# Pair 0 of an audio tower goes sequence by sequence, and one table orders each engine

## The chip, the cores and the metric

The kernel runs on the 8 cores of one Trainium2 chip. The batch of 64 sequences is split into 8 per core, and no core talks to another. The time is that of the slowest core, in microseconds of the device; a profile shows one execution of the slowest core, here core 4. PE is the matrix engine, DVE the vector engine, ACT the scalar engine, POOL the general one.

## The reference

Each sequence has 375 steps of 64 features. A token stage (four dense layers with tanh and a 15-tap convolution of stride 2) makes 188 tokens of it. Then come four residual stages, each behind a layer norm:

```
h = tok(x)                                   # 375 x 64 -> 188 x 64
h = h + attn0(norm(h))                       # 32 heads of width 2, causal, rms norm on q and k
h = h + experts(norm(h))                     # 16 experts, 64 -> 128 -> 64, best 2 by a gate, norm inside
h = h + attn1(norm(h))                       # 8 heads of width 8, norm on q and k;
                                             # of 188 scores a row keeps its best 56
h = h + ffn(norm(h))                         # 64 -> 256 -> 64, for the best 93 tokens by a router
```

In attn1 the 56 best scores of every row (188 rows x 8 heads x 64 sequences) have to be found. The router's choice needs the rank of every token's weight among the 188 of its sequence.

## The kernel before

A core treats its 8 sequences as 4 pairs; a tile mostly holds both sequences of a pair side by side (188 + 188 = 376 columns, or 94 partitions of four token groups). A pair passes through: token stage (tok), attention 0 in 16 steps of two heads (its matmuls L630 to L658, the exponentials on ACT), a "middle" (normalising y0, projection, h1 with its norm, the gate's logits and weights), 16 experts (two matmuls up L725, L726, ACT copies L1201 and L1203, the product on POOL L1512, the matmul down L738), the moe norm (mixed, L1891), keys and queries of attention 1 (L771) and their norm (norm_heads, L1918), scores in 8 chunks of 3 tiles of 188 columns, then values, and the "back" (projection, norm, router, ffn).

DVE finds the best 56 of a row as 7 rounds of 8: the first maximum of a chunk is three MAX8 (L1953), which wait for ACT's copy of the scores (L1251); then `topk` (L1958) alternates MATCH_REPLACE8 (L1973) and MAX8 (L1968) on a tile. These 1248 instructions are called picks here. When a chunk is picked, ACT exponentiates what remains (L1266), POOL takes the difference (L1521) and PE multiplies by the values. `choose` (L2039) ranks the router's weights of one pair in 13 DVE instructions: eight comparisons (L2050, L2052), an addition, a sum (L2058), the decision, and two steps that put the ffn's result into the output. It needs the router's weights that PE spreads over partitions (L910, L914).

Everything is written as one in-order stream per engine. On DVE, `middle(i)` and `beside(i)` (L2005, L2017) run the stages of pair i and the first maxima of pair i - 1 in the order of DVE_ORDER and DVE_BESIDE; between any two steps `fill()` puts in as many picks of earlier chunks as the next number of FILLS says. The other engines have similar loops with their own tables (MIDDLE_ORDER, UNKEPT_AT, VALUES_AT and so on), with special cases for the first pair. All `choose` calls stand behind the last pick:

```
for i in range(PAIRS):
    middle(i)
    beside(i)
...
for _ in picks:
    pass
choices = chain(*(choose(i) for i in range(PAIRS)))
```

Of the kernel before, what the change touches and what calls it, by code (L numbers as in the profile page):

```python
# [85 lines left out]

class Stages:
# [16 lines left out]
def ln_steps(x):  # L104
# [27 lines left out]
              + ["lg"] + [f"gm{t}" for t in range(4)] + [f"gi{t}" for t in range(4)]  # L132
              + ["gif", "gd", "e1", "e2", "g1p", "p1", "p2", "e1p", "e2p", "G", "G1", "Gr", "G2", "Gr2", "G3"])
# [5 lines left out]
PE_REST = ["moeT", "hn2T", "qk1"] + [f"kqT{f}" for f in range(4)]  # L139
ACT_REST = ["moec", "hn2Tc"] + [f"kqTc{f}" for f in range(4)]  # L140
# [23 lines left out]
POOL_KEEP = ["h2k"]  # L164

# [34 lines left out]
FILLS = [  # L200
    [],
# [1969 lines left out]
```

## Time and profile before

| what | value |
|---|---|
| median of 3 runs, us | 746.73 (746.59 to 748.69) |
| profiled execution, us | 748.5 |
| its span on core 4, us | 747.0 |
| spans of the 8 cores, us | 741.7 to 747.0 |
| DVE busy | 602.4 us, 81% |
| PE busy | 463.7 us, 62% |
| ACT busy | 369.7 us, 49% |
| POOL busy | 173.1 us, 23% |

The span runs from the first to the last instruction of the core; the execution's own time is a little longer. Busy shares are means over the whole span, and the program has stages with different limits, so the rows below are given by stage: what DVE does in each stretch, when its first maximum and its last pick run, and what it waits for.

### The profile page before, as it was taken

What the parts mean: (1) busy time and instruction counts of PE and PEld (TensorE: products, weight loads), DVE (VectorE), ACT (ScalarE), POOL (GpSimd) and SP (SyncE); (2) the same over time, 40 slices, a digit from 0 to 9 for tenths busy, and PEclk for the clock granted to TensorE, in tenths of its full rate; (3) what the DMA queues carried; (4) which work ended last, traced back from release to release, by engine and by line L of the source; (5) the groups of instructions that cost most, each with busy time, mean ns of one, the idle gap of its engine ahead of it and who ended that gap; (6) DMA issues with size and microseconds to landing.
All of it is one profiled execution on the core that took longest, in us unless ns stands there. A gap on an engine that the chain in (4) does not pass through costs nothing.

```text
span 747.0 us, 14453 instructions; the slowest of 8 cores (741.7 to 747.0 us)
## 1 busy us (share of the span) xinstructions
PE 463.7 (62%) x3608; PEld 271.3 (36%) x3608; DVE 602.4 (81%) x2849; ACT 369.7 (49%) x843; POOL 173.1 (23%) x195
## 2 busy tenths in 40 slices
PE   3449848897447896645598965379533444853243
PEld 1326534344334344434344543134222222532121
DVE  6550441456599999989999999899999999999767
ACT  2134546646766464676566765565514740431111
POOL 4000022541202454320242230145222100021200
PEclk9966967969557998855599985579555555555555
DMA  6000000000000000000000000000000000000000
GB/s 196 11 1 1 2 1 1 1 2 3 0 2 2 0 3 2 1 1 2 1 2 1 3 3 0 1 2 1 1 1 1 1 1 0 1 1 1 0 5 16
DMA packets 1758, 5.17 MB, mean 7 GB/s; under 512 B 162, under 2 KB 1038, under 8 KB 1548
## 3 DMA queue, kind: packets, MB, share of 16 engines
q1 hardware_dynamic: 1676, 4.25, 1.8%
q8 instruction: 30, 0.49, 0.3%
q14 instruction: 52, 0.43, 0.2%
HBM read 3.86 MB, written 0.39 MB: 6 GB/s over the span
## 4 chain that ended last, share of the span: by engine, by line
DVE 37%; PE 25%; issue 20%; ACT 10%; POOL 5%; DVEq 1%; DMA 1%; ACTq 0%; POOLq 0%; SPq 0%
DVE w_s L1973 9%; DVE m L1968 6%; PE ps_s L725 4%; PE ps_s L630 2%; PE ps_y L738 2%; DVE m L1953 2%; PE ps_y L654 2%; DVE lnt L1704 2%; PE ps_s L639 1%; PE ps_v L859 1%; ACT w_s L1266 1%; POOL e_s L1521 1%; DVE lnt L1707 1%; ACT w_s L1251 1%; DVE lnt L1701 1%
## 5 line engine op out<-in xcount | busy, mean ns | idle before, releaser
L1973 DVE MATCH_REPLACE8 w_s<-m,w_s 128x188 f32<-128x188 f32 x672 | 222.4, 343 | 0.0
L1968 DVE MAX8 m<-w_s 128x8 f32<-128x188 f32 x576 | 173.0, 348 | 0.2 <-issue 0.2
L1521 POOL TENSOR_TENSOR e_s<-e_s,w_s 128x564 f32<-128x564 f32 x32 | 44.1, 1380 | 250.4 <-ACT w_s L1266 250.4
L1512 POOL TENSOR_TENSOR hp<-hrg 128x376 f32<-128x376 f32 x64 | 63.0, 995 | 104.7 <-ACT hrg L1203 104.3
L847 PE MATMUL ps_u<-pack_tok,e_s 128*128 128x128 f32 x64 | 25.1, 393 | 95.0 <-POOL e_s L1521 60.8
L1165 ACT ACTIVATE e<-ps_s 128x752 f32<-128x752 f32 x64 | 51.0, 797 | 39.6 <-PE ps_y L658 32.2
L725 PE MATMUL ps_s<-hn1T,pack_up 128*128 128x376 f32 x128 | 59.9, 553 | 8.1 <-ACT w_s L1251 8.1
L1274 ACT COPY pt<-ps_u 128x380 f32<-128x380 f32 x64 | 30.2, 472 | 59.7 <-PE ps_u L849 59.3
L1266 ACT ACTIVATE w_s<-w_s,nmax 128x188 f32<-128x188 f32 x96 | 36.4, 445 | 42.6 <-DVE w_s L1973 42.5
L1973 DVE MATCH_VALUE_LOAD w_s<-m,w_s 128x8 f32 x672 | 56.4, 84 | 0.2 <-issue 0.2
L1201 ACT ACTIVATE hrg<-ps_s,pack_down 128x376 f32<-128x376 f32 x64 | 37.1, 579 | 34.8 <-PE ps_s L726 33.5
L859 PE MATMUL ps_v<-pt,vp 128*32 128x188 f32 (+2 forms) x384 | 40.9, 372 | 17.0 <-ACT pt L1274 16.9
L847 PEld LDWEIGHTS ps_u<-pack_tok,e_s 128*128 128x128 f32 x64 | 9.4, 146 | 108.9 <-issue 107.8
L630 PE MATMUL ps_s<-hidden_keys,ident_b 128*128 128x496 bf16 x128 | 43.1, 423 | 0.9 <-DVE kT L413 0.8
L859 PEld LDWEIGHTS ps_v<-pt,vp 128*32 128x32 f32 x384 | 32.5, 148 | 30.2 <-issue 27.3
L1259 ACT ACTIVATE e_s<-w_s,nmax 128x188 f32<-128x188 f32 x96 | 36.3, 446 | 13.1 <-DVE nmax L1956 12.8
L1953 DVE MAX8 m<-w_s 128x8 f32<-128x188 f32 x96 | 27.7, 344 | 16.0 <-ACT w_s L1251 15.3
L654 PE MATMUL ps_y<-e,vp 128*32 128x188 f32 x512 | 37.9, 372 | 4.2 <-ACT e L1166 4.2
L725 PEld LDWEIGHTS ps_s<-hn1T,pack_up 128*128 128x128 f32 x128 | 23.4, 212 | 23.4 <-issue 20.9
L639 PEld LDWEIGHTS ps_s<-qT,kT 15*128 15x128 bf16 x512 | 19.8, 99 | 31.6 <-issue 31.4
L738 PE MATMUL ps_y<-hp,pack_down 128*64 128x376 f32 x128 | 27.9, 513 | 4.1 <-POOL hp L1512 4.1
L1203 ACT COPY hrg<-ps_s 128x376 f32<-128x376 f32 x64 | 30.2, 471 | 0.0
(298 smaller groups left out, 1016.1 us busy)
## 6 DMA issues: line engine op xcount, KB each, us to landing
pack_up<-in_up SPq DMA_DIRECT2D x1, 1160.5 KB, 12.1
x_in<-in_x SPq DMA_DIRECT2D x4, 187.5 KB
pack_attn<-in_attn SPq DMA_DIRECT2D x1, 666.5 KB, 9.5
pack_down<-in_down SPq DMA_DIRECT2D x1, 585.5 KB, 13.1
out<-x_in SPq DMA_DIRECT2D x4, 94.0 KB
pack_tok<-in_tok SPq DMA_DIRECT2D x1, 322.0 KB, 4.5
pack_taps<-in_taps SPq DMA_DIRECT2D x1, 275.4 KB
hsum<-in_rows SPq DMA_DIRECT2D x1, 2.5 KB
```

The source lines that it names most:

```text
L630: pe.matmul(ps_s[n % 2][:, b, 0:2 * UNIT], ident_b[:], hidden_keys[:].unsqueeze(1).broadcast_to([P, 2, UNIT]), start=True, stop=False, ski ...
L654: pe.matmul(ps_y[32 * c:32 * c + 32, T * u:T * u + T], vp0[0][:, u, w], e0[:, n % 2, c, 0:T], start=(m == 0), stop=False, skip_group_check ...
L725: pe.matmul(bank(e % 2)[:, 0:2 * T], w1e[:, e, :], hn1T_room[:], start=True, stop=True)
L738: pe.matmul(ps_y[r:r + D, 0:2 * T], w2e[:, e, :], hp[:, e % RING, :], start=(e == 1), stop=(e >= E - 2), skip_group_check=True).then_inc(* ...
L859: last = pe.matmul(ps_v[32 * g:32 * g + 32, T * u + n0:T * u + n1], vp1[m][:, u, 32 * h:32 * h + 32], pt[m][:, at:at + n1 - n0], start=(j ...
L1165: act.activation(dst[:, :, :, 0:T], src[:, :, :, 0:T], ACT.Exp)
L1266: last = act.activation(w_s[:, k, t, :], w_s[:, k, t, :], ACT.Exp, bias=nmax[:, k, t:t + 1])
L1512: pool.tensor_tensor(hp[:, e % RING, :], hr[:, e % RING, :], hg[:, e % RING, :], ALU.mult).then_inc(*pool_f.step(f"hp{e}"))
L1521: pool.tensor_tensor(e_s[:, k], e_s[:, k], w_s[:, k], ALU.subtract).then_inc(*pool_t.step(f"kept{k}"))
L1953: dve.max(m8[:, k, t, :], w_s[:, k, t, :]).then_inc(*dve_s.step(f"m{k}t{t}"))
L1968: dve.max(m8[:, k, t, :], w_s[:, k, t, :]).then_inc(*dve_t.step(f"k{k}r{r}m{t}"))
L1973: dve.match_replace(w_s[:, k, t, :], m8[:, k, t, :], w_s[:, k, t, :], NEG)\
```

## The change

Stages get an index n instead of a pair: n = 0 and 1 are the two sequences of pair 0 by themselves, n = 2, 3, 4 are pairs 1, 2 and 3 as before. For n < 2 a stage works on half the tile: 188 columns instead of 376 for an expert, two token groups instead of four for a norm. The sequences of pair 0 have PSUM banks of their own: their middle, moe and key chain goes through ps_u (`chain_bank`), and their heads and scores through ps_v and ps_x joined to ps_vx, one chunk at a time. Their first-max chunks 0 to 3 belong to sequence 0, 4 to 7 to sequence 1, so the first four need sequence 0 alone. Some small operations of the gate are merged (gm and gi have one step each).

The loops over middle and beside go. Each engine runs one string table, PE_ORDER, ACT_ORDER, POOL_ORDER, DVE_ORDER, whose tokens name stage, index and step; FILLS becomes one list for the whole program. In DVE_ORDER the choices of pairs 0, 1 and 2 stand before the last picks; that of pair 3 stays behind them. DVE executes 352 instructions before the first maximum (275 before), as a half-width stage has as many instructions as a full one, and 1895 from there on (1886 before).

```diff
+def places(n):
+    if n < 2:
+        return [(2 * n + t, t, n) for t in range(2)]
+    return [(2 * t + u, t, u) for t in range(2) for u in range(2)]
+def columns(n):
+    return slice(T * n, T * n + T) if n < 2 else slice(0, 2 * T)
...
+DVE_ORDER = """
+nt:1 yn:0 ro:1 sc:1 h1:0 lg:0 G:0 yn:1 h1:1 nt:2 lg:1 G:1 mx:0 ro:2 nh:0 mx:1 fq:0 sc:2 nh:1 max:0.0 fq:1 max:0.1
...
-DVE_ORDER = ["yn", "m0", "m1", "h1", "lg", "m2", "m3", "G", "m4", "m5", "m6", "m7"]
-DVE_BESIDE = ["ba", "bn", "nt", "ro", "mx", "nh", "sc"]
...
-                    pe.matmul(bank(e % 2)[:, 0:2 * T], w1e[:, e, :], hn1T_room[:], start=True, stop=True)
+                    pe.matmul(bank(e % 2)[:, c], w1e[:, e, :], hn1T_room[:, c], start=True, stop=True)
...
+            def first_heads_T(n):
+                pe.wait_ge(*dve_p1.of("q1_3", n))
+                pe.wait_ge(*act_p1.of("k1_3", n))
...
+            for what, at, k in in_order(DVE_ORDER):
+                fill()
+                if what == "rest":
+                    for _ in picks:
+                        pass
+                elif what in alone:
+                    alone[what](at)
+                else:
+                    stages[what](at, k)
```

In the tokens, nt, ro and sc are the norm, roots and scaling of a pair's tokens for attention 0; yn, h1, lg and G its normalised result, residual with norm, gate logits and gate weights; mx the moe norm; nh the norm of attention 1's heads; fq the split of the scaled queries into bf16 terms; max:i.k the first maximum of chunk k; ba and bn the back; ch the choice.

On DVE around the first maximum (L1953 before, L1947 after), the rows before are these; ps_x of L1813 is attention 0 of pair 1:

```order
L1813 RECIPROCAL rec<-ps_x 94x128
L1815 TENSOR_TENSOR yn<-ps_x,rec 94x256
L1953 MAX m<-w_s 128x8 x3
L1956 TENSOR_SCALAR nmax<-m 128x3
L1953 MAX m<-w_s 128x8 x3
L1956 TENSOR_SCALAR nmax<-m 128x3
L1828 TENSOR_TENSOR h<-ps_x,h_1 94x256
L1714 BN_STATS stats<-h 94x6 x4
L1973 MATCH_REPLACE w_s<-m,w_s 128x188
```

and the changed program has these; e_s holds the heads of sequence 1:

```order
L1941 TENSOR_TENSOR e_s<-e_s,n 94x2x128
L1947 MAX m<-w_s 128x8 x3
L1950 TENSOR_SCALAR nmax<-m 128x3
L1764 TENSOR_TENSOR e_s<-e_s,gam 94x128
L1767 TENSOR_TENSOR e_s<-e_s,bet 94x128
L581 CAST z<-e_s 94x16x24
L1777 TENSOR_TENSOR e_s<-e_s,z 94x128
L581 CAST z<-e_s 94x16x2x8
L1967 MATCH_REPLACE w_s<-m,w_s 128x188
```

The normalisation of pair 1's attention has moved behind the first maximum, and the split of sequence 1's queries stands between the first and the second.

On PE, the key projection of attention 1 (L771 before, L912 after) with the transposes in front of it (L794, L952) stood late among the attention steps of pair 1:

```order
L654 MATMUL ps_y<-e,vp 32x188 x4
L658 MATMUL ps_y<-e,vp 32x60 x4
L794 MATMUL ps_x<-pack_tok,hn 128x94 x2
L630 MATMUL ps_s<-hidden_keys,ident_b 128x496 x2
L639 MATMUL ps_s<-qT,kT 128x188 x4
L639 MATMUL ps_s<-qT,kT 128x60 x4
L654 MATMUL ps_y<-e,vp 32x188 x4
L658 MATMUL ps_y<-e,vp 32x60 x4
L771 MATMUL ps_x<-pack_attn,hn2T 94x256 x2
```

and now stands, for sequence 0, right behind the last expert of sequence 1 (L851 up, L868 down):

```order
L851 MATMUL ps_s<-hn1T,pack_up 128x188
L852 MATMUL ps_s<-gT,pick 128x188
L868 MATMUL ps_y<-hp,pack_down 64x188 x2
L739 MATMUL ps_s<-hidden_keys,ident_b 128x496 x2
L748 MATMUL ps_s<-qT,kT 128x188 x4
L748 MATMUL ps_s<-qT,kT 128x60 x4
L868 MATMUL ps_y<-hp,pack_down 64x188 x2
L739 MATMUL ps_s<-hidden_keys,ident_b 128x496 x2
L748 MATMUL ps_s<-qT,kT 128x188 x4
L748 MATMUL ps_s<-qT,kT 128x60 x4
L952 MATMUL ps_u<-pack_tok,hn 64x94 x2
L912 MATMUL ps_u<-pack_attn,hn2T 94x128 x2
```

Between the last expert and the projection there are two attention steps of pair 1 in place of ten.

On DVE, the first choice (L2050, L2052 before; L2015, L2017 after) stood behind the last pick:

```order
L1968 MAX m<-w_s 128x8 x3
L1973 MATCH_REPLACE w_s<-m,w_s 128x188 x3
L2050 TENSOR_SCALAR hrg<-ps_s 94x188
L2052 SCALAR_TENSOR_TENSOR hrg<-ps_s,zq 94x188
L2050 TENSOR_SCALAR hrg<-ps_s 94x188
```

and now follows the first maximum of pair 3's last chunk (L1947), with some 290 picks still to come:

```order
L1967 MATCH_REPLACE w_s<-m,w_s 128x188 x2
L1947 MAX m<-w_s 128x8 x3
L1967 MATCH_REPLACE w_s<-m,w_s 128x188
L1950 TENSOR_SCALAR nmax<-m 128x3
L1962 MAX m<-w_s 128x8 x3
L2015 TENSOR_SCALAR hrg<-ps_s 94x188
L2017 SCALAR_TENSOR_TENSOR hrg<-ps_s,zq 94x188
L2015 TENSOR_SCALAR hrg<-ps_s 94x188
```

Three of the four choices, 39 instructions, have gone from behind the last pick to before it.

## Rows read from the trace of the kernel before

**Rows 1.** The page: the span, and section 1, busy us (share of span) xinstructions.

```profile
span 747.0 us, 14453 instructions; the slowest of 8 cores (741.7 to 747.0 us)
...
PE 463.7 (62%) x3608; PEld 271.3 (36%) x3608; DVE 602.4 (81%) x2849; ACT 369.7 (49%) x843; POOL 173.1 (23%) x195
```

**Rows 2.** Busy time by stage: stretch, length, then PE, PEld, DVE, ACT, POOL.

```profile
196.00:300.00 104.00, 72.34 (x573) 41.35 (x572) 100.77 (x507) 63.36 (x154) 32.64 (x39) 0.75 0.01 1
300.00:704.00 404.00, 237.24 (x1733) 141.07 (x1731) 387.42 (x1988) 207.43 (x495) 90.82 (x88) 0.64 0.00 1
704.00:747.00 43.00, 17.56 (x62) 9.11 (x62) 27.13 (x78) 7.13 (x14) 2.40 (x4) 0.50 0.03 9
```

**Rows 3.** Timeline of DVE, lead-in: start, us, operation, [idle before, releaser].

```profile
154.77 0.42 DVE L1896 TENSOR_TENSOR yn<-hn,ps_x 94x256 f32<-94x256 f32 x1 [4.71 <-PE ps_x L761]
...
162.55 0.60 DVE L1714 BATCH_NORM_STATS2 stats<-h 94x6 f32<-94x64 f32 x4
...
166.98 0.42 DVE L1916 TENSOR_TENSOR hn<-cen,lnt 94x256 f32<-94x256 f32 x1
...
172.80 0.75 DVE L1922 TENSOR_TENSOR qk<-ps_x,pack_attn 94x256 f32<-94x256 f32 x2 [5.40 <-PE ps_x L771]
...
181.26 0.42 DVE L1798 TENSOR_TENSOR hrg<-hrg,gam 94x256 f32<-94x256 f32 x1
...
185.71 0.68 DVE L1757 TENSOR_TENSOR qk<-qk,qk0s 94x512 f32<-94x512 f32 x1
...
188.49 0.28 DVE L1769 TENSOR_SCALAR negc<-rx,room 94x128 f32<-94x128 f32 x1
...
195.78 0.87 DVE L1953 MAX8 m<-w_s 128x8 f32<-128x188 f32 x3 [5.21 <-ACT w_s L1251]
...
198.64 0.87 DVE L1953 MAX8 m<-w_s 128x8 f32<-128x188 f32 x3 [1.72 <-ACT w_s L1251]
```

**Rows 4.** Timeline of PE: pair 0's first and last expert, pair 3's router spread.

```profile
117.55 1.00 PE L725 MATMUL ps_s<-hn1T,pack_up 128*128 128x376 f32 x1
...
151.04 0.85 PE L738 MATMUL ps_y<-hp,pack_down 128*64 128x376 f32 x4 [2.30 <-POOL hp L1512]
...
729.98 1.33 PE L914 MATMUL ps_s<-ones,x_in 1*94 1x1 f32 x8
```

**Rows 5.** Timeline of DVE, tail: last pick, choices.

```profile
703.89 0.35 DVE L1973 MATCH_REPLACE8 w_s<-m,w_s 128x188 f32<-128x188 f32 x1
...
724.86 0.41 DVE L2050 TENSOR_SCALAR hrg<-ps_s 94x188 f32<-94x188 f32 x1
...
736.99 0.41 DVE L2050 TENSOR_SCALAR hrg<-ps_s 94x188 f32<-94x188 f32 x1
...
742.71 0.42 DVE L2069 TENSOR_TENSOR x_in<-x_in,hsum 94x256 f32<-94x256 f32 x1
```

**Rows 6.** Timeline of DVE before the experts and beside them.

```profile
98.18 0.42 DVE L1828 TENSOR_TENSOR h<-ps_x,h 94x256 f32<-94x256 f32 x1 [2.28 <-PE ps_x L687]
...
133.83 0.60 DVE L1714 BATCH_NORM_STATS2 stats<-h 94x6 f32<-94x64 f32 x4 [18.17 <-ACT h L1081]
...
137.89 0.98 DVE L1704 TENSOR_TENSOR lnt<-lnt 94x4 f32<-94x4 f32 x1
...
142.81 0.42 DVE L1740 TENSOR_TENSOR hn<-cen,lnt 94x256 f32<-94x256 f32 x1
```

**Rows 7.** Groups by form from 60 to 196 us: busy us, mean ns of one.

```profile
L1203 ACT COPY hrg<-ps_s 128x376 f32<-128x376 f32 x16 | 7.5, 470 | 0.0
...
L1086 ACT COPY hn0T<-ps_x 128x188 f32<-128x188 f32 x2 | 0.6, 317 | 1.6 <-PE ps_x L794 1.6
...
L1767 DVE TENSOR_TENSOR rx<-qk0s 94x128 f32<-94x128 f32 x2 | 0.6, 288 | 0.2
...
L1512 POOL TENSOR_TENSOR hp<-hrg 128x376 f32<-128x376 f32 x16 | 15.8, 1000 | 29.5 <-ACT hrg L1203 29.4
```

**Rows 8.** Waits of DVE over the whole span: us, times, longest.

```profile
DVE m L1953 <- ACT w_s L1251: 15.3, 13, 5.2
```

More of the change, by code:

```diff
@@ L97, in of, with parsed, in_order @@
         return self.stage[name].of(name, i)
+def parsed(token):
+    what, _, at = token.partition(":")
+    at, _, k = at.partition(".")
+    return what, int(at or 0), int(k or 0)
+def in_order(tokens):
+    return [parsed(token) for token in tokens.split()]
 def newton(x):
@@ new lines, in moe_T, with turned_hn2, queries_keys1 @@
+                last.then_inc(*pe_f.step("moeT"))
+            def turned_hn2(n):
+                pe.wait_ge(*dve_f.of("hn2", n))
+                to_features(hn2, chain_bank(n), n).then_inc(*pe_f.step("hn2T"))
+            def queries_keys1(n):
+                pe.wait_ge(*act_f.of("hn2Tc", n))
+                rows = slice(D * n, D * n + D) if n < 2 else slice(0, P)
+                w = P if n < 2 else 2 * P
+                for t in range(2):
+                    o = chain_bank(n)[0:TP, w * t:w * t + w].rearrange("p (k c) -> p k c", k=2)
+                    last = pe.matmul(o, hn2T[rows, TP * t:TP * t + TP], w_qkv1[rows, 0:2, rows], start=True, stop=True)
+                last.then_inc(*pe_f.step("qk1"))
@@ L1028, in _ @@
[L1028 to L1041 removed]
+            attended = [attention0(i) for i in range(PAIRS)]
@@ new lines, in _ @@
+            mixed = [experts(n) for n in range(PAIRS + 1)]
+            stages = {"a": lambda i, k: attended[i](k), "x": lambda n, k: mixed[n](k), "rows": rows0, "tok": first,
+                      "score": scores1, "val": values1, "ffz0": lambda i, _: back_ffz(i, 0), "ffz1": lambda i, _: back_ffz(i, 1)}
+            alone = {"y0T": y0T, "yn0T": yn0T, "proj0": proj0, "hn1T": turned_hn1, "gate": gate, "gT": turned_gates,
+                     "moeT": moe_T, "hn2T": turned_hn2, "qk1": queries_keys1, "fheads": first_heads_T, "heads": heads_T,
+                     "v0": first_v0, "v1": v1, "y1T": back_y1T, "yn1T": back_yn1T, "proj1": back_proj1, "h3T": back_h3T,
+                     "route": back_route, "spread": spread, "ffo": back_ffo, "ffT": back_ffT}
@@ L1043, in _ @@
+            for what, at, k in in_order(PE_ORDER):
+                if what in alone:
+                    alone[what](at)
+                else:
+                    stages[what](at, k)
         @block.scalar
@@ L1431, in _ @@
-            for n in range(36):
-                back(PAIRS - 1, n)
+            stages = {"a": attended, "x": expert, "rows": rows0, "parts": parts0, "tok": first, "keys1": first_keys1,
+                      "parts1": parts1, "score": scores1, "exps": exps1, "un": unkept1, "val": values1,
+                      "gelu0": lambda i, _: back_gelu(i, 0), "gelu1": lambda i, _: back_gelu(i, 1)}
+            alone = {"y0T": y0c, "yn0T": yn0Tc, "hn1T": hn1Tc, "gexp": gexp, "gT": gTc, "moec": moec, "hn2T": hn2Tc,
+                     "fheads": first_heads_T, "heads": heads_T, "v0": first_v0, "v1": v1, "y1T": back_y1,
+                     "yn1T": back_yn1T, "h3T": back_h3T, "route": back_route, "ffo": back_ffo, "ffT": back_ffT}
@@ L1434, in _ @@
+            for what, at, k in in_order(ACT_ORDER):
+                if what in alone:
+                    alone[what](at)
+                else:
+                    stages[what](at, k)
         @block.gpsimd
@@ L1621, in _ @@
+            alone = {"sq": squares, "f1": first_parts, "f2": second_parts, "h1b": shifted_h1, "fgains": first_gains1,
+                     "gains": gains1, "keep": keep, "order": order_tokens}
+            for what, at, k in in_order(POOL_ORDER):
+                if what in alone:
+                    alone[what](at)
+                else:
+                    stages[what](at, k)
         @block.vector
@@ L1709, in rounds, with centre @@
                     dve.wait_ge(*steps.of(f"{tag}_n{r}c", i))
-            def centre(src, tag, i, steps, between=None):
-                for n in range(4):
+            def centre(src, tag, i, steps, between=None, rows=slice(0, 4)):
+                for n in range(rows.start, rows.stop):
                     last = dve.bn_stats(stats[:, n, :], src[:, n, :])
@@ L1717, in centre @@
                 dve.wait_ge(*steps.of(f"{tag}_st", i))
-                for n in range(4):
+                for n in range(rows.start, rows.stop):
                     last = dve.bn_aggr(mv[:, n, :], stats[:, n, :])
@@ new lines, in projected @@
+            def projected(n):
+                rows = own(n)
+                width = D * len(places(n))
+                dve.wait_ge(*pe_f.of("proj0", n))
+                dve.tensor_tensor(h1[:, rows].rearrange("p n c -> p (n c)"), chain_bank(n)[0:TP, 0:width],
+                                  h0[pair_of(n) % 2][:, rows].rearrange("p n c -> p (n c)"), ALU.add).then_inc(*dve_f.step("h1"))
+                fill()
+                dve.wait_ge(*dve_f.of("h1", n))
+                centre(h1, "c", n, dve_f, rows=rows)
+                dve.tensor_tensor(hn1[:, rows], cen[:, rows], over(lnt[:, 4, rows]), ALU.mult).then_inc(*dve_f.step("hn1"))
@@ L2077, in _ @@
[L2077 to L2088 removed]
+            due[0] = iter(FILLS)
+            choices = [choose(i) for i in range(PAIRS)]
+            stages = {"max": first_max, "ch": lambda i, _: next(choices[i])}
```

1165 lines of the change are left out of this document (527 added, 638 removed), and 33 rows, old and new, of tables (FILLS, MIDDLE_ORDER).

## The prediction, made before the changed kernel was run

> **What bounds the kernel now.** I read the page first: DVE is busy 602.4 of 747.0 us, PE 463.7 [rows 1]. Busy time by stage comes next: from 196 to 300 us DVE works 100.8 of 104 us, from 300 to 704 us 387.4 of 404, from 704 to the end 27.1 of 43 [rows 2]. So the program has three parts: a lead-in until the first maximum of pair 0 can be taken, a long stretch in which DVE is hardly ever free, and a tail. Then the timeline of DVE gives their borders: the first maximum (L1953) starts at 195.78 [rows 3], the last pick (L1973) at 703.89 and ends at 704.24 [rows 5]. Span = 195.8 (lead-in) + 508.4 (full stretch) + 42.8 (tail) = 747.0. In the lead-in DVE waits for others, so what counts there is the chain of pair 0; in the full stretch each microsecond of added DVE work is a microsecond of time; in the tail it is the chain behind the last pick. The change touches all three.
>
> The profiled execution took 748.5, 1.5 more than its span; the median of the runs is 746.73, 1.8 less than that. I sum spans and take 0.3 off for the median.
>
> **Lead-in: two half chains in place of one.** Before, both sequences of pair 0 go in step: the residual sum h1 starts at 98.18 [rows 6], the first expert at 117.55, the last down-projection at 151.04 [rows 4]. From there it is one serial chain: moe norm from 154.77 until 167.4, 5.40 us for the transposes and the key projection, head norm 172.80 to 181.2, the split of the queries 181.26 to 185.7, scaling of pair 1 until 188.8, then the normalisation of pair 1's attention and 5.21 us of waiting until the copied scores are there at 195.78 [rows 3]. That is 44.7 us behind the last expert.
>
> Now sequence 0 runs ahead. Its h1 need not wait for sequence 1's attention, only for DVE's roots and scaling of pair 1 in front of it; I take 92 for 98.18. Half-size chain and gate save some 2 to 3 us more, so its experts start at about 109 (8.7 earlier). A half-width copy on ACT takes 317 ns where the full one takes 470 [rows 7], two thirds. So 16 half experts cost ACT about two thirds of 33.5 us (151.04 - 117.55), that is 22, with the token work of pair 1 still between: until 131, and sequence 1's own middle, which shares ACT, holds its experts until about 135. Those then run with little between them: POOL's product of a full expert takes 1000 ns [rows 7], two thirds of it 0.67, 16 of them 10.7; start, drain (the wait before the last down-projection is 2.30 [rows 4]) and the last pieces of token work add 4.3: 15. The last expert ends at 150, no more than a microsecond from now; bounds 146 (no sharing on ACT) and 157 (halves as dear as wholes for a third of them).
>
> Behind it only the rest of sequence 1 is left, while sequence 0's norm is done earlier. Serial on DVE: transposes and projection 3.7 (5.40 less what half widths and one attention step fewer ahead save), head norm of sequence 0 6.1 (8.4 for both), moe norm of sequence 1 10.3 (12.6 for both), split 2.8 (4.4), scaling of pair 1 3.0, head norm of sequence 1 6.1, and 1 of waiting for the scores, which the last two cover nearly. The halves come from the form rows: 94x128 costs 0.29 [rows 7] where 94x256 costs 0.42 [rows 3], and the many small steps of a norm cost the same at any width. Sum 33.0. First maximum at 150 + 33 = 183.0, against 195.78: 12.8 earlier. Bounds 178 and 190 from those of the experts, with the last wait at 0 or 2.
>
> **Full stretch: more work moves in.** By the orders of the two programs, DVE executes nine more instructions from the first maximum on (1895 for 1886, choices included): the query split of sequence 1, 2.8 us, now stands behind the first maximum, and the reciprocal and product of pair 1's attention, which stood between the scaling (over at 188.77) and the wait (195.78 - 5.21 = 190.57), at most 1.8, I take 1.4: +4.2. The choices of pairs 0, 1 and 2, 13 instructions each, stood behind the last pick; now they stand among the picks, where about 290 are left to do. One choice takes 6.14 us (736.99 to 743.13 [rows 5]). With picks between its dependent steps the gaps shrink, so 5.9: +17.7, bounds 17.0 and 18.4. Nothing hides these, as DVE is the engine that is never free here.
>
> Waiting: of 15.3 us of maxima waiting for ACT's copies [rows 8] 5.21 lie at the border, the other 10.1 inside. The 1.72 at 198.64 [rows 3] goes because the split fills it; of the other 8.4 I let a fifth go, as every maximum now has its own number of picks ahead: -3.5. Bounds: -10.1, or +6 if the experts of pair 1, which start no earlier than pair 0's chain lets PE and ACT go, don't keep up.
>
> **Tail.** Before, the tail's last 18.3 us on DVE are three choices back to back, 724.86 to 743.13, though the last thing pair 3 needs, the spread of its router values on PE, ends at 731.31 (729.98 + 1.33 [rows 4]). After, only choice 3 is left: 731.4 + 6.1 = 737.5, and the output ends 3.9 behind (747.0 - 743.13): 741.4. The tail becomes 37.2, 5.6 shorter. Bounds -5.6 and -7, if the router is also reached earlier.
>
> **Sum.** 183.0 + 508.4 + 4.2 + 17.7 - 3.5 + 37.2 = 747.0: the 12.8 and the 5.6 are spent on 21.9 of added work less 3.5 of waiting. Median 746.7: no change. The likeliest case's own range, from the small terms, is 742 to 752.
>
> A rule speaks against the half chains. The row first: the norm of pair 1's tokens takes 9.4 us (133.83 to 143.2) while POOL makes expert products of 1000 ns, and a 94x4 operation in it lasts 0.98 [rows 6, 7]; the same fifteen steps of the norm that ends the lead-in's moe stage take 4.9 (162.55 to 167.4 [rows 3]), with other work on POOL. The Trainium skill, "SBUF — State Buffer", section "SBUF: two separate sides", says that DVE and GpSimd share one pair of ports, that the first to start holds it for its whole instruction and the other waits. The trace agrees in kind (0.98 against 1000 ns). By that rule all the small steps of sequence 1's h1 norm and of sequence 0's moe norm, which now fall among POOL's expert products, are slowed; by the row alone only some are.
>
> **Rivals.**
> 1. Faster, 739: the lead-in runs at the good bounds. For it: on this core PE is idle for long stretches before 122, and sequence 0's token work now goes into them; if sequence 0's experts start at 105 instead of 109 (-4) and the other waits inside the stretch go down to 3.2 (another 3.4), the time is 746.7 - 7.4 = 739.3. Against it: ACT carries both chains between 105 and 135.
> 2. Slower, 756: sequence 1's middle is held up by POOL. The place is DVE between 115 and 135. A norm that takes 4.9 elsewhere takes 9.4 beside expert products; if both norms of that stretch pay 4.5, the first maximum is 9.0 later, at 192.0: 746.7 + 9.0 = 755.7. It decides against the kernel from about 2.3 us of such delay on. For it: the long operations of [rows 6]. Against it: a half-width product on POOL is shorter, so each blocked step waits less.
> 3. Slower, 754: the early start is given back. Picks of pair 0 begin 13 us earlier, but pair 1's scores still need its experts; if DVE runs dry in front of them for about 7 us, the time is 746.7 + 7 = 754. For it: ACT and PE are what DVE waits for now. Against it: 312 picks of pair 0 and the middle of pair 1 fill some 130 us.
> 4. The tables don't do what they say: the first maximum stays at 195 since sequence 0's head norm waits for sequence 1. Then 759; the order of PE speaks against it, and I give it next to nothing.
>
> **How the numbers follow.** Likeliest case 0.47, of which 0.12 lies below 744.5, 0.24 within and 0.11 above 749.0 (0.3% is 2.2 us, about what a measurement of this kernel can tell from no change). Rival 1 0.27, rival 2 0.12, rival 3 0.11, rival 4 0.03. Faster 0.12 + 0.27 = 0.39; slower 0.11 + 0.12 + 0.11 + 0.03 = 0.37; the same 0.24. The range 736 to 757 leaves out the outer parts of the rivals, some 0.18.
>
> **What would show it.** The first maximum between 178 and 190; choices 0 to 2 ahead of the last pick at about 5.9 each; first maximum to last pick 508.4 + 18.4 = 526.8; 37 us from the last pick to the end; one pair of head norms at about 6.1 each. A wait of DVE over 3 us between the maxima of pair 0 and those of pair 1 means rival 3; small operations of 0.5 us between 115 and 135 mean rival 2. I am wrong if the stretch between first maximum and last pick is not longer than before, or if the lead-in shrinks by less than 6 or more than 18.

## The result, and the profile after

The changed kernel takes 735.77 us (median of 4 runs, 734.89 to 738.4), the kernel before 747.54 in the same job (4 runs, 746.59 to 748.69): a ratio of 0.9848, 95% interval 0.9817 to 0.9879. It is 1.5% faster. The forecast was no change, 746.7; the measured time lies 11 us below it and 0.2 us below the low end of the range.

The profiled execution took 738.4, with a span of 736.9 on core 5. Over the eight cores the span is 730.3 in the mean, and was 744.0 in the kernel before. The page of the changed kernel, span and busy times, answers to [rows 1]:

```profile
span 736.9 us, 15026 instructions; the slowest of 8 cores (727.4 to 736.9 us)
...
PE 474.9 (64%) x3707; PEld 281.0 (38%) x3707; DVE 605.8 (82%) x2935; ACT 377.5 (51%) x887; POOL 176.9 (24%) x216
```

DVE has 3.4 us more to do than before and the span is 10.1 us shorter: more of the span is used. The timeline of DVE at the end of the lead-in, in the changed kernel, answers to [rows 3] (start, us, operation, [idle before, releaser]):

```profile
153.83 0.48 DVE L1911 TENSOR_TENSOR qk<-ps_u,pack_attn 94x128 f32<-94x128 f32 x2 [5.22 <-PE ps_u L912]
...
161.32 0.28 DVE L1877 TENSOR_TENSOR yn<-hn,ps_u 94x128 f32<-94x128 f32 x1
...
171.38 0.28 DVE L1764 TENSOR_TENSOR e_s<-e_s,gam 94x128 f32<-94x128 f32 x1
...
173.94 0.68 DVE L1723 TENSOR_TENSOR qk<-qk,qk0s 94x512 f32<-94x512 f32 x1
...
177.13 0.48 DVE L1911 TENSOR_TENSOR qk<-ps_u,pack_attn 94x128 f32<-94x128 f32 x2 [0.41 <-PE ps_u L912]
...
183.34 0.86 DVE L1947 MAX8 m<-w_s 128x8 f32<-128x188 f32 x3
```

The first maximum starts at 183.34 instead of 195.78, and the wait of 5.21 in front of it is gone. On PE, the first expert matmul of sequence 0 and the last down-projection of sequence 1, which answer to [rows 4]:

```profile
102.53 0.97 PE L851 MATMUL ps_s<-hn1T,pack_up 128*128 128x188 f32 x2 [0.55 <-ACT gT L1285]
...
149.97 0.54 PE L868 MATMUL ps_y<-hp,pack_down 128*64 128x188 f32 x4
```

And the timeline of DVE in the tail of the changed kernel, which answers to [rows 5]:

```profile
698.55 0.34 DVE L1967 MATCH_REPLACE8 w_s<-m,w_s 128x188 f32<-128x188 f32 x1
708.35 0.35 DVE L1784 RECIPROCAL rec<-ps_u 94x32 f32<-94x32 f32 x1 [9.46 <-PE ps_u L968]
...
713.70 0.42 DVE L1981 TENSOR_TENSOR h<-ps_u,h2k 94x256 f32<-94x256 f32 x1 [4.48 <-PE ps_u L1061]
...
726.41 0.41 DVE L2015 TENSOR_SCALAR hrg<-ps_s 94x188 f32<-94x188 f32 x1 [6.81 <-PE ps_s L1083]
...
732.57 0.42 DVE L2034 TENSOR_TENSOR x_in<-x_in,hsum 94x256 f32<-94x256 f32 x1
```

The last pick ends at 698.89, and the span runs 38.0 us on: DVE waits three times for PE, 20.75 us in all, and then does one choice. So the three parts are 183.3 + 515.6 + 38.0 = 736.9; before they were 195.8 + 508.4 + 42.8 = 747.0. The gain of the lead-in is 12.4, that of the tail 4.8; forecast were 12.8 and 5.6. What was missed lies in the full stretch, which grew by 7.1 us and not by 18.4.

Busy time of DVE from the first maximum to the last pick, first in the kernel before (length, then PE, PEld, DVE, ACT, POOL, the granted clock of PE, and DMA):

```profile
195.78:704.24 508.46, 309.76 (x2304) 182.55 (x2304) 488.65 (x2493) 271.01 (x648) 123.46 (x127) 0.66 0.00 1
```

and in the changed kernel:

```profile
183.34:698.90 515.56, 321.62 (x2462) 188.30 (x2460) 498.98 (x2542) 281.44 (x667) 127.97 (x136) 0.66 0.01 2
```

49 more instructions (39 of the choices; the page counts an instruction of two parts twice) and only 10.3 us more busy time, although the choices alone were to bring 17.7. Adding up the whole timeline of DVE in that stretch, from the start of each instruction to the start of the next, I get this table (my own sums; idle is the waits named in the timeline):

| us | before, core 4 | after, core 5 |
|---|---|---|
| picks | 367.3 | 366.8 |
| first maxima | 25.4 | 25.1 |
| choices 0 to 2 | 0 | 16.0 |
| all other work | 97.9 | 92.8 |
| idle | 17.5 | 14.5 |

The other work holds 2.9 us that moved in (the rest of the query split 2.2, reciprocal and product of pair 1's attention 0.7). Without them 89.9 are left of 97.9: operations that the change does not touch became 8.0 us cheaper. It is no matter of the two cores chosen: over the eight cores of each run the other work is 98.3 in the mean before (97.2 to 99.1) and 92.8 after (92.5 to 93.1), the idle time 16.3 and 12.8.

Which ones fell most is seen in the groups by form in that stretch (busy us, mean ns of one). The kernel before:

```profile
L1704 DVE TENSOR_TENSOR lnt<-lnt 94x4 f32<-94x4 f32 x39 | 12.8, 327 | 0.0
L1764 DVE TENSOR_TENSOR qk0s<-qk 94x256 f32<-94x256 f32 x1 | 2.6, 2629 | 0.1
L1912 DVE TENSOR_TENSOR h<-yn,h 94x256 f32<-94x256 f32 x3 | 2.5, 828 | 0.0
L1871 DVE TENSOR_TENSOR ge<-ge,gs 94x64 f32<-94x64 f32 x6 | 2.4, 416 | 0.0
```

The changed kernel, the same four operations in its order of lines:

```profile
L1665 DVE TENSOR_TENSOR lnt<-lnt 94x4 f32<-94x4 f32 x39 | 9.8, 251 | 0.0
...
L1894 DVE TENSOR_TENSOR h<-yn,h 94x256 f32<-94x256 f32 x3 | 1.2, 415 | 0.0
L1851 DVE TENSOR_TENSOR ge<-ge,gs 94x64 f32<-94x64 f32 x6 | 1.2, 218 | 0.0
...
L1730 DVE TENSOR_TENSOR qk0s<-qk 94x256 f32<-94x256 f32 x1 | 0.4, 422 | 0.1
```

Same form, same count, and together 20.3 us before and 12.6 after. Others rose: the two TENSOR_SCALAR groups on lnt from 6.7 to 9.6 together, nmax from 5.1 to 6.2. What made one long before is told by the timelines of DVE and of POOL in the kernel before, laid side by side. DVE:

```profile
280.11 1.64 DVE L1912 TENSOR_TENSOR h<-yn,h 94x256 f32<-94x256 f32 x1
281.68 0.34 DVE L1968 MAX8 m<-w_s 128x8 f32<-128x188 f32 x1
...
309.02 2.63 DVE L1764 TENSOR_TENSOR qk0s<-qk 94x256 f32<-94x256 f32 x1
```

POOL:

```profile
280.09 1.38 POOL L1521 TENSOR_TENSOR e_s<-e_s,w_s 128x564 f32<-128x564 f32 x1 [0.83 <-ACT w_s L1266]
281.44 0.58 POOL L1473 TENSOR_SCALAR qk0s<-qk0s 94x256 f32<-94x256 f32 x1
...
308.51 1.52 POOL L1548 TENSOR_TENSOR hrg<-hrg,bet 94x512 f32<-94x512 f32 x1
310.00 1.37 POOL L1521 TENSOR_TENSOR e_s<-e_s,w_s 128x564 f32<-128x564 f32 x1
```

The sum h starts 0.02 us behind POOL's kept subtraction (L1521, what is left of the scores of a chunk) and ends 0.28 behind that one's end, at 1.64 us instead of 0.42. The operation at 309.02 outlasts two instructions of POOL. To add this up, I take each instruction of the other work in the stretch against the shortest of its operation and shape in the same run, and put what is over to the instruction of POOL that ran when it started (my own sums). That is 33.8 us before and 25.6 after, 8.2 less, which is the whole of the 8.0. In the kernel before, 11.3 of it lie beside the kept subtraction, with 11 instructions that lost 0.1 us or more; in the changed kernel 3.8, with 6. Beside the expert products it is 12.2 and 11.4, beside other work of POOL 5.7 and 6.2, beside none 4.6 and 4.2. Over the eight cores the part beside the kept subtraction is 11.1 to 11.8 before and 3.2 to 4.3 after. So the new order happens to keep those two apart. (Expectations below give 8.8 and 1.7, or 2.5, for this part; by this working it is 11.3 and 3.8.) Whether the cheaper operations are also where the time came from is what the experiments ask.

### The profile page after: what moved, and what is told of

Its sections match the earlier page's. It is cut to its first block, busy times and chain, and to the rows that moved or that the text cites. A ratio compares the mean times of both kernels' runs of the same rounds, so it can differ in the third digit from the quotient of the medians.

```text
span 736.9 us, 15026 instructions; the slowest of 8 cores (727.4 to 736.9 us)
## 1 busy us (share of the span) xinstructions
PE 474.9 (64%) x3707; PEld 281.0 (38%) x3707; DVE 605.8 (82%) x2935; ACT 377.5 (51%) x887; POOL 176.9 (24%) x216
## 4 chain that ended last, share of the span: by engine, by line
PE 32%; DVE 30%; issue 20%; ACT 11%; POOL 4%; DVEq 1%; DMA 1%; POOLq 0%; ACTq 0%; SPq 0%
DVE w_s L1967 9%; DVE m L1962 6%; PE ps_s L851 5%; PE ps_y L868 3%; PE ps_s L739 3%; PE ps_y L767 2%; PE ps_s L748 2%; POOL hp L1516 1%; ACT e_s L1356 1%; PE ps_vx L1027 1%; DVE m L1947 1%; ACT w_s L1348 1%; PE ps_s L852 1%; POOL e_s L1521 1%; ACT w_s L1363 1%
## 5 line engine op out<-in xcount | busy, mean ns | idle before, releaser
L1521 POOL TENSOR_TENSOR e_s<-e_s,w_s 128x564 f32<-128x564 f32 x32 | 44.6, 1395 | 268.9 <-ACT w_s L1363 268.9
L1013 PE MATMUL ps_u<-pack_tok,e_s 128*128 128x128 f32 x64 | 25.1, 393 | 111.5 <-POOL e_s L1521 97.2
L1516 POOL TENSOR_TENSOR hp<-hrg 128x376 f32<-128x376 f32 (+1 forms) x80 | 65.9, 838 | 62.4 <-ACT hrg L1296 52.2
L851 PE MATMUL ps_s<-hn1T,pack_up 128*128 128x376 f32 (+1 forms) x160 | 65.5, 500 | 2.2 <-ACT gT L1285 1.2
L1294 ACT ACTIVATE hrg<-ps_s,pack_down 128x376 f32<-128x376 f32 (+1 forms) x80 | 41.4, 517 | 29.5 <-PE ps_s L852 27.3
L1967 DVE MATCH_VALUE_LOAD w_s<-m,w_s 128x8 f32 x672 | 54.3, 81 | 0.5 <-DVE m L1962 0.2
L1027 PE MATMUL ps_vx<-pt,vp 128*32 128x188 f32 (+2 forms) x384 | 40.6, 370 | 12.7 <-ACT pt L1371 12.7
L1027 PEld LDWEIGHTS ps_vx<-pt,vp 128*32 128x32 f32 x384 | 32.4, 147 | 25.2 <-issue 22.3
L851 PEld LDWEIGHTS ps_s<-hn1T,pack_up 128*128 128x128 f32 x160 | 28.9, 218 | 21.5 <-issue 19.7
L767 PE MATMUL ps_y<-e,vp 128*32 128x188 f32 x448 | 33.7, 378 | 2.1 <-ACT e L1259 2.1
L868 PE MATMUL ps_y<-hp,pack_down 128*64 128x376 f32 (+1 forms) x160 | 30.2, 454 | 6.1 <-POOL hp L1516 5.8
L1296 ACT COPY hrg<-ps_s 128x376 f32<-128x376 f32 (+1 forms) x80 | 32.7, 409 | 0.0
L1947 DVE MAX8 m<-w_s 128x8 f32<-128x188 f32 x96 | 27.6, 343 | 2.7 <-ACT w_s L1348 2.3
## 6 DMA issues: line engine op xcount, KB each, us to landing
pack_up<-in_up SPq DMA_DIRECT2D x1, 1160.5 KB, 12.2
```

Source lines behind the costliest of these rows:

```text
L767: pe.matmul(o[32 * c:32 * c + 32, T * u:T * u + T], vp0[0][:, u, w], e0[:, n % 2, c, 0:T], start=(m == 0), stop=False, skip_group_check=True)
L851: pe.matmul(bank(e % 2)[:, c], w1e[:, e, :], hn1T_room[:, c], start=True, stop=True)
L868: pe.matmul(ps_y[r:r + D, c], w2e[:, e, :], hp[:, e % RING, c], start=(e == 1), stop=(e >= E - 2), skip_group_check=True).then_inc(*pe_f.s ...
L1027: last = pe.matmul(ps_v[32 * g:32 * g + 32, T * u + n0:T * u + n1], vp1[m][:, u, 32 * h:32 * h + 32], pt[m][:, at:at + n1 - n0], start=(j ...
L1516: pool.tensor_tensor(hp[:, e % RING, c], hr[:, e % RING, c], hg[:, e % RING, c], ALU.mult).then_inc(*pool_f.step(f"hp{e}"))
L1521: pool.tensor_tensor(e_s[:, k], e_s[:, k], w_s[:, k], ALU.subtract).then_inc(*pool_t.step(f"kept{k}"))
```

## Experiments

Theory: DVE is the sum of the stretch, and the three added choices are paid in full (16 us); the start of the heads of sequence 0 ahead of the rest brings the lead-in; the 8 us come from small operations that no longer collide with POOL. Rival: the chain of a pair through PE, ACT and POOL sets the pace of the stretch, and what DVE saves turns into waits.

**Choices behind the last pick again.** The changed kernel, with the choices 0 to 2 in the waits of the tail. FILLS is adapted, so that the picks that stood between the choices stand ahead of ba:2 and bn:2:

```diff
 max:3.5 max:3.6 max:3.7
-ch:0.0 ... ch:0.12 ba:2 ch:1.0 ... bn:2 ch:1.10 ... ch:2.12 ba:3 bn:3 ch:3.0 ... ch:3.12 rest:0
+ba:2 bn:2 rest:0 ch:0.0 ... ch:1.7 ba:3 ch:1.8 ... bn:3 ch:2.0 ... ch:2.12 ch:3.0 ... ch:3.12
```

> The changed kernel with the choices of pairs 0 to 2 behind the last pick again, put into the three waits of the tail (9.5, 4.5 and 6.8 us). Theory: DVE is the limit between first maximum and last pick, so the 16.0 us that the trace gives for the three choices there, and the 1.4 that they wait, come off in full: that stretch 515.6 - 17.3 = 498.3; the tail grows from 38.0 to 38 to 40, as its 20.8 us of waits hold the 18.4 us of choices; time 717 to 722. By the prediction's own terms (17.7 off, 5.6 of tail back) 723.7. Rival: the choices stand in waits that DVE would have anyway, so nothing comes off and the time stays at 735 to 737.

Measured: 719.91 us (717.7 to 721.41), ratio to before 0.9637 (0.9609 to 0.9666). From the first maximum to the last pick, its core 1 shows 482.85 us of busy DVE in 499.07:

```profile
182.10:681.17 499.07, 322.12 (x2462) 188.81 (x2460) 482.85 (x2504) 280.15 (x667) 127.86 (x136) 0.66 0.01 1
```

The stretch lost 16.5 us, and the tail stayed at 38.0. Its timeline of DVE shows why:

```profile
690.62 0.35 DVE L1784 RECIPROCAL rec<-ps_u 94x32 f32<-94x32 f32 x1 [0.79 <-PE ps_u L968]
...
695.62 0.42 DVE L1981 TENSOR_TENSOR h<-ps_u,h2k 94x256 f32<-94x256 f32 x1 [0.85 <-PE ps_u L1061]
...
708.69 0.41 DVE L2015 TENSOR_SCALAR hrg<-ps_s 94x188 f32<-94x188 f32 x1 [0.75 <-PE ps_s L1083]
```

These are the three waits of 9.46, 4.48 and 6.81 of the changed kernel; the three choices stand in them (the first and most of the second's comparisons ahead of 690.62, the second's end behind it, the third ahead of 708.69). So the choices cost their whole length where the table put them and nothing in the tail. The kernel before had its choices in the tail too, the first in the waits and the other three behind everything; the changed kernel took three from there into the one stretch that has no room.

**Heads of sequence 0 behind those of sequence 1.** PE's token of the first split heads is moved one step back, and it waits for sequence 1's norm:

```diff
-fheads:0 qk1:1 a:1.10 score:0.0
+qk1:1 fheads:0 a:1.10 score:0.0
...
+                    pe.wait_ge(*dve_f.of("g_norm", 1))
```

> The changed kernel in which the head transposes of sequence 0 wait until the head norm of sequence 1 is done, so that the early start of pair 0's scores is lost. Theory: every microsecond until the first maximum is one of time; that maximum comes 6 to 9 us later (190 to 192 for 183.3), DVE idles in front of it and the time is 742 to 745. Rival: the early start is given back later, since pair 1's work sets the pace: 735 to 738.

Measured: 742.52 (741.89 to 743.02), ratio 0.9946 (0.9926 to 0.9965), 6.7 us more than the changed kernel. On its core 0 the wait in front of the first maximum is back, with 5.21 in [rows 3]:

```profile
187.31 0.87 DVE L1948 MAX8 m<-w_s 128x8 f32<-128x188 f32 x3 [6.67 <-ACT w_s L1349]
```

The first maximum was expected at 190 to 192; on the slowest core it came 4.0 us later than in the changed kernel, and the time is as expected all the same. The stretch behind it is as long as on the changed kernel's slowest core (515.9). Over the 8 cores the first maximum lies at 183.2 to 187.3, in the changed kernel at 176.9 to 183.3, in the mean 5.8 later; the stretch is 1.5 longer in the mean, the span 7.4. So what moves the first maximum moves the end by at least as much, and some 6 us of the lead-in hang on this one overlap.

**POOL in pieces, in the changed kernel.** Expert products of pairs 1 to 3 in two halves, kept subtractions in three parts, so that an operation of DVE that hits one waits less (the subtraction is shown):

```diff
-                pool.tensor_tensor(e_s[:, k], e_s[:, k], w_s[:, k], ALU.subtract).then_inc(...)
+                for t in range(3):
+                    last = pool.tensor_tensor(e_s[:, k, t], e_s[:, k, t], w_s[:, k, t], ALU.subtract)
+                last.then_inc(...)
```

> The changed kernel with POOL's long operations cut: expert products of pairs 1 to 3 in two halves of 188 columns, the subtraction behind the picks in three parts of 188. Theory: small DVE operations are held until POOL's running instruction ends (operations beside expert products last 12.4 us in all over their shortest form, beside the subtraction 2.5); with pieces of 0.6 us where it was 1.0 and 1.4 that is about halved: 6 to 8 us off, 728 to 730. Rival: the number of collisions rises as their length falls (POOL is busy longer in all), or the long operations have another cause: 735 to 738.

Measured: 742.02 (739.95 to 743.96), ratio 0.9943 (0.9924 to 0.9963): 6 us slower than the changed kernel and outside both expectations. The theory had the operations right and the time wrong. DVE's other work went down by 6.9 us, to 85.9, but its idle time in the stretch went up by 12.6, to 27.1; in the mean of the eight cores it is 7.5 less and 15.2 more. The waits of DVE over the whole span (us, times, longest), which in the changed kernel are 10.0 for qk0s, 0.2 for yn on ps_vx and 2.3 for m:

```profile
DVE qk0s L1716 <- POOL rx L1461: 14.3, 3, 5.8
...
DVE yn L1882 <- PE ps_vx L896: 6.0, 2, 4.7
...
DVE m L1952 <- ACT w_s L1348: 5.1, 11, 1.8
```

POOL is busy 193.1 us with the pieces, 176.9 without, and the pairs' chain runs through it.

**Kept subtraction in three parts, in the kernel before.** The edit shown above, alone.

> The kernel before with nothing but POOL's subtraction behind the picks cut into three parts of 188 columns. Theory: eight collisions with this 1.38 us operation cost DVE 8.8 us there and 1.7 in the changed kernel, which is most of what the stretch lost against the prediction; with parts of 0.6 us they cost about 3: 5 to 6 off, 741 to 742.5. Rival: the operations of DVE that last long there are long for another reason, 746 to 748.

Measured: 745.09 (743.72 to 747.83, 10 runs), ratio 0.9981 (0.9968 to 0.9995), between the two expectations. The operations did become shorter, so they were not long for another reason; but of 7.6 us that the other work lost on the slowest core (90.3 after 97.9), 7.5 came back as idle time (25.0 after 17.5). In the mean of the eight cores 7.2 were lost and 5.9 came back, and the stretch is 1.2 us shorter. Its waits, against 15.3 in [rows 8] and 6.7 for qk in the kernel before:

```profile
DVE m L1955 <- ACT w_s L1251: 18.7, 16, 5.2
...
DVE qk L1924 <- PE ps_x L771: 10.2, 3, 5.4
```

Here the rival of this section holds for the most part: to save the collisions is little gain by itself.

**Picks ahead of the waits.** The version with the choices behind, with 24 picks moved ahead of the waits it had left, out of longer runs of picks behind them:

```diff
 counts of picks ahead of a step (FILLS)
-h1:3 9    max:1.0 21   lg:2 9    nt:3 68   lg:4 0   max:2.5 33   mx:4 1   nh:4 22
+h1:3 22   max:1.0 8    lg:2 13   nt:3 64   lg:4 3   max:2.5 30   mx:4 5   nh:4 18
```

> The choices behind the last pick as in the run before, and 24 picks moved to stand in front of the waits that the stretch still has on PE (13 ahead of pair 2's residual, 4, 3 and 4 elsewhere, each taken from the next number of the same list). Theory: a wait in front of which picks are put vanishes without a cost, since DVE's work is the limit as a whole; of the 14.1 us of waits some 6 to 7 go: 712 to 715. Rival: the picks moved ahead are missing behind, where the next stage then waits (the maxima of pair 2 and pair 3): 718 to 721.

Measured: 713.52 (712.81 to 715.06), ratio 0.9569 (0.9553 to 0.9585), the best version of all, 4.3% faster than the kernel before. Idle time in the stretch of core 1: 7.8 after 14.1, as the theory has it. In the mean of the eight cores it is 9.6 after 12.0. Over the four executions of each, the cores end 3.3 us earlier in the mean than with the choices behind alone; the rest of the 6.4 us by which the time is shorter lies in how late the slowest core ends. The largest wait in the stretch of core 1 stands where picks were taken away (timeline of DVE):

```profile
322.67 0.87 DVE L1947 MAX8 m<-w_s 128x8 f32<-128x188 f32 x3 [3.30 <-ACT w_s L1348]
```

**The same, with the kept subtraction in three parts.** The edit of POOL on top of the run before.

> The same, with POOL's subtraction behind the picks cut into three parts of 188 columns (the expert products as they are). Theory from the two runs with cut operations: DVE's own cost falls by 1 to 2 us here, as few collisions with this operation are left, and waits for POOL or PE grow by as much: within 2 us of the run without. Rival: the waits that grew in the run with all of POOL's operations cut came from this one: 6 us or more slower.

Measured: 721.04 (716.47 to 722.23, 5 runs), ratio 0.9678 (0.9661 to 0.9695), 7.5 us slower than without. That is the number of the rival on record (6 or more), but not its waits: the profiled execution (span 714.9), the fastest of the five, has in the mean of the cores 1.9 us less of other work and 2.3 more of idle time than the run before, and its mean span is 711.9 after 711.5, as the theory had it. In the four slower executions one to three cores end at 716.5 to 720.7 and the others at 713.3 or earlier, where no core of the run before ended behind 713.5. Why those cores are late is not known.

**Eight picks put back.** The best version, with 8 of the 13 picks again ahead of pair 1's first maximum, out of the 46 ahead of ba:0.

```diff
-max:1.0 8    ba:0 46
+max:1.0 16   ba:0 38
```

> The version with the choices behind the last pick and picks moved ahead of the waits, with eight of the picks ahead of pair 1's first maximum put back there (13 had been taken away, and a wait of 3.3 us had come up in front of it at 322.67) and taken from the long run of picks behind the last of that pair's maxima instead. By the theory that waits with picks ahead of them go, 2 to 3 us less than the 713.5 of that version: 710 to 712 us. By the rival that the pair's chain sets the pace, 713 to 714.

Measured: 714.4 (712.83 to 717.48), ratio 0.9573 (0.9538 to 0.9608): no difference to the best version, and the rival's number. The timeline of DVE on its core 0:

```profile
322.72 0.87 DVE L1947 MAX8 m<-w_s 128x8 f32<-128x188 f32 x3 [0.92 <-ACT w_s L1348]
...
352.76 0.35 DVE L1784 RECIPROCAL rec<-ps_u 94x32 f32<-94x32 f32 x1 [2.37 <-PE ps_u L968]
```

2.4 us of the first wait went and 2.37 came up 30 us later, where the 8 picks were missing. The same reciprocal started without a wait, at 352.72, on core 1 of the best version.

**Picks ahead of the waits of the kernel before.** 60 picks in all (the text on record says 54):

```diff
 FILLS of pairs 1, 2 and 3 in the middle
-yn:2 20  m0:2 14  m5:2 7   m6:2 5   ba:2 44  mx:2 0  nh:2 22  sc:2 43
+yn:2 26  m0:2 20  m5:2 11  m6:2 10  ba:2 23  mx:2 4  nh:2 35  sc:2 26
-m5:3 5   m6:3 5   ba:3 47  mx:3 0   nh:3 20  sc:3 88  m6:4 4   m7:4 41
+m5:3 9   m6:3 11  ba:3 37  mx:3 3   nh:3 23  sc:3 82  m6:4 10  m7:4 35
```

> The kernel before, with 54 picks moved ahead of the places at which its VectorE waited in the stretch (rec at 315 to 320 us, the first maxima at 324 to 365, qk at 423, the first maxima at 477 to 481, yn at 522, the maximum at 597), taken from the long runs of picks just behind them; nothing else is changed. Theory: VectorE's own work and waits are the sum of the stretch, so a wait that gets picks ahead of it goes, and the picks that were moved are missing from later runs that nobody waits for: of 17.5 us of idle time some 8 go, 736 to 740 us. Rival (the chain of a pair through TensorE, ScalarE and GpSimd sets the pace): the waits come back at the next step of the pair, and the time stays at 744 to 748 us.

Measured: 747.52 (745.52 to 749.66, 10 runs), ratio 1.0006 (0.9992 to 1.002). The time is the rival's, and the theory failed in a way that can be read. Every wait that was aimed at is gone; two others stand in the timeline of DVE, core 2:

```profile
382.46 0.35 DVE L1814 RECIPROCAL rec<-ps_u 94x32 f32<-94x32 f32 x1 [5.16 <-PE ps_u L810]
...
451.31 0.95 DVE L1814 RECIPROCAL rec<-ps_x 94x128 f32<-94x128 f32 x1 [5.20 <-PE ps_x L810]
```

In the kernel before these started without a wait, 0.2 and 2.9 us earlier:

```profile
382.27 0.35 DVE L1813 RECIPROCAL rec<-ps_u 94x32 f32<-94x32 f32 x1
...
448.42 0.95 DVE L1813 RECIPROCAL rec<-ps_x 94x128 f32<-94x128 f32 x1
```

They are the steps whose runs of picks were cut, 44 to 23 (ba:2) and 43 to 26 (sc:2, just ahead of yn:3). Those long runs were no spare time; they covered the 5 us until PE's result was there. This is neither theory as it was stated: the sum holds (other work 100.6, idle 16.2), but a pick covers a wait only once.

**Both.** The last run's picks and the kept subtraction in three parts.

> The run before this one (the kernel before with 54 picks moved ahead of its waits) with one edit more: GpSimd's kept subtraction of each first choice as three instructions instead of one, which by itself made VectorE's small operations 7.6 us shorter and its waits 7.5 us longer in the kernel before. Theory (the shorter operations became waits only because the picks stood behind those waits and not ahead of them): with the picks ahead, 5 to 7 us faster than the run before this one. Rival (GpSimd's own chain is longer in three pieces, and VectorE waits for it wherever the picks stand): within 2 us of the run before this one, its operations 7 us shorter and its waits as much longer.

Measured: 744.46 (742.7 to 745.81, 10 runs), ratio 0.9973 (0.9962 to 0.9984), 3.1 us faster than the run without the parts, between the two readings. Its stretch is 3.6 us shorter (505.8), out of 9.7 less of other work and 5.5 more of idle time; in the mean of the eight cores 3.2 out of 7.6 and 3.8 more (with rounding). So with other places of the picks some two fifths of the saving are kept, where it was 1.2 of 7.2 in the kernel before.

## Why the prediction missed

The steps in the order in which the prediction put them:

- **Lead-in: right at its end, not on the way, and in part by luck.** The way to the experts was off: the residual sum h1 of sequence 0 starts at 85.3 (forecast 92), its first expert at 102.5 (109), its last one ends at 126.4 (131). That gives nothing, as sequence 1's experts start at 133.5 (135) all the same. The last down-projection ends at 150.5 (149.97 and 0.54 us long), forecast 150. Behind it the transposes and projection take 3.3 (forecast 3.7), the head norm of sequence 0 takes 7.5 (6.1), moe norm of sequence 1 10.1 (10.3), split 2.6 (2.8), scaling 2.8 (3.0), the wait 0.4 (1) and the head norm of sequence 1 6.2 (6.1): 32.8 for 33.0, in which the misses cancel. First maximum at 183.34, forecast 183.0. The 32.8 hold on every core (32.6 to 32.8); the 150 is that of the slowest core alone, as the other seven have their last expert done at 144.3 to 147.4. In the mean of the eight cores the first maximum comes 14.9 earlier (193.5 to 178.6).
- **Choices: right in kind, 1.7 too much.** 16.0 for 17.7. That they are paid in full was shown by putting them back.
- **Work that moved in: 1.3 too much.** 2.9 for 4.2: the rest of the split, with picks between its steps, took 2.2 for 2.8, and the reciprocal and product 0.7 for 1.4.
- **Waiting: right in size, not in kind.** 3.0 less, forecast 3.5. But the waits of maxima for ACT in the stretch went from 10.1 to 2.3, of which only 3.5 were forecast to go, and new ones on PE came that were not forecast (5.4 for h, 4.60 of it at once, and 2.86 for qk).
- **Tail: right to 0.8.** 38.0 for 37.2.
- **What was left out: 8 us.** The step that failed is the one that never was written as a term: "508.4" was carried over from the kernel before, as if all work that stays would cost the same. It had 33.8 us in it by which operations outlasted their shortest form, and with the new orders of DVE and POOL that part came out at 25.6, nearly all of the difference beside the kept subtraction. With 8.0 + 1.7 + 1.3 less, 0.5 and 0.3 less for picks and maxima and 0.5 more of waiting, the 526.8 become 515.5; measured 515.6.

From the bound of the prediction, "wrong if the stretch is not longer", it stayed on the right side by 7.1 us, but a stretch that grew by 7.1 and not by 18.4 is the difference between no change and 1.5% faster.

The rivals: **faster, 739** had the sign and nearly the time (735.8), but not the mechanism. Its first condition was met, with sequence 0's experts at 102.5 where it asked for 105, and on the slowest core the first maximum was no earlier than forecast for that; the waits did not go down by 6.9. **Slower by POOL in sequence 1's middle** showed its sign and not its cost: of 44 small operations on lnt between 112 and 148, 16 last 0.36 to 0.55 us, some 4.4 us in all over 0.16 each. But sequence 1's h1 norm takes 4.6 (112.67 to 117.29) and not 9.4, and the first maximum is where it was forecast without them. The prediction had read the mechanism off [rows 6] for the new code alone, and not asked what it costs the old one. **Early start given back** named its sign, a wait of over 3 us between the maxima of pair 0 and of pair 1: there is one, in front of pair 2's residual sum and not of pair 1's scores, and the idle time of the stretch is smaller all the same:

```profile
311.64 0.42 DVE L1802 TENSOR_TENSOR h<-ps_vx,h 94x256 f32<-94x256 f32 x1 [4.60 <-PE ps_vx L811]
```

**Tables that do nothing** fell with the first maximum.

What stays open: why the 8 us came out as time in the changed kernel. That the operations are shorter, and beside what they were long, is measured. But cut out by themselves they came back as waits: in the mean of the cores 5.9 of 7.2 in the kernel before, 15.2 for 7.5 in the changed one (both edits lengthen POOL's own work, which a new order does not), and 3.8 of 7.6 with the picks elsewhere. The changed kernel has them shorter and its idle time smaller at once. No run separates what its tables do there, collision by collision and wait by wait.

## What to carry to other kernels

Where one engine is full, the price of a stretch is not its sum of unchanged work: list what its operations take beyond their shortest form before you carry a sum over, since a new order deals that part anew. Put loose work into waits that are there anyway (the three choices cost 16 us among the picks and nothing in the tail), and before you take filler from a long run look what the run covers: twice here the wait only moved to the place from which the filler came. A saving on the full engine counts only if the step behind it is ready earlier too. And look at every core before you call a forecast right: six of the eight cores had their first maximum some 5 us ahead of the forecast that the slowest one met.

## What the runs showed of the hardware

Not every operation of DVE is held by POOL. In the kernel before, from 100 to 705 us on core 4, I took the operations that start while POOL works and those that do not, each against the shortest of its operation and shape in that run. Beside POOL, 25 TENSOR_TENSOR with both inputs in SBUF take 0.69 us more in the mean, 28 SCALAR_TENSOR_TENSOR 0.51, 11 TENSOR_SCALAR 0.64 (away from POOL 0.01 to 0.02), while 4 TENSOR_TENSOR with one input in PSUM (tiles ps_x and ps_u) take 0.02 more, 136 MATCH_REPLACE8 0.02 and 144 MAX8 0.04, as they do elsewhere. In the changed kernel 14 TENSOR_TENSOR with an input in PSUM take 0.01 more beside POOL, 26 others 0.35. The MAX8 at 281.68 above runs its 0.34 us beside POOL. So the picks, 367 us of the stretch, never paid; only the small work between them did. The Trainium skill, "SBUF — State Buffer", section "Who interferes with whom", says that a DVE instruction with at most one input in SBUF and outside the two-port modes does not contend, while one with two such inputs does, and a tensor_scalar can. The trace agrees for TENSOR_TENSOR, MAX8 and TENSOR_SCALAR, with the numbers just given. The prediction took the rule more broadly, from the section on the two sides alone.

The core that ends last is not always the same, and most of the difference arises in the lead-in. In the run with the choices behind, core 1 ends at 719.2 and core 2 at 711.1, and of these 8.1 us 4.9 are there at the first maximum (182.10 and 177.24). Busy time by stage (length, PE, PEld, DVE, ACT, POOL, then the mean granted clock of PE) for core 1:

```profile
40.00:80.00 40.00, 35.12 (x507) 23.09 (x511) 17.11 (x53) 25.33 (x50) 2.77 (x4) 0.87 0.01 2
80.00:110.00 30.00, 19.95 (x85) 13.31 (x85) 12.17 (x51) 12.47 (x30) 6.76 (x12) 0.56 0.00 1
```

for core 2:

```profile
40.00:80.00 40.00, 37.52 (x520) 24.35 (x521) 16.61 (x52) 25.28 (x49) 2.92 (x4) 1.00 0.01 2
80.00:110.00 30.00, 19.94 (x96) 13.53 (x95) 13.25 (x58) 14.73 (x37) 8.34 (x14) 0.66 0.00 1
```

and for core 6:

```profile
40.00:80.00 40.00, 37.53 (x521) 23.97 (x519) 16.40 (x52) 24.96 (x48) 2.78 (x4) 0.82 0.01 2
80.00:110.00 30.00, 19.22 (x92) 13.13 (x91) 12.80 (x57) 14.36 (x36) 8.10 (x14) 0.66 0.00 1
```

Until 40 us cores 1 and 2 were granted the upper level, 2.4 GHz (1.00), with PE busy 18.0 and 19.6 us. From 40 to 80 core 2 kept it throughout; core 1, with 0.87, was at the lower level, 1.2 GHz, for a part, and recorded 507 matmuls for 520 there and 85 for 96 behind. The part from 40 to 80 is not what made it late: core 6 had 0.82 there, recorded 521, and has its first maximum at 177.69. What goes with a late first maximum is the stretch from 80 to 110. In this run and in that of the changed kernel, the 13 cores with 0.66 there have it at 175.6 to 178.7, the three with 0.56 to 0.59 at 180.1 to 183.3. Whether the clock is the cause of that is not shown. The gain of the lead-in is not a matter of the clock alone: in the kernel before, the four cores with 0.96 to 1.00 from 40 to 80 have their first maximum at 191.3 to 193.2, the other four (0.63 to 0.66) at 193.9 to 195.8. The changed kernel's core 5 (736.9) has 0.58 from 80 to 110, its core 2 (727.4) 0.66. The forecast 183.0 met the slow core; six of the eight had their first maximum at 176.9 to 178.7, so that some 5 us of the time are the one core's.
